# First chunk of a conditioned residual + mixture-of-experts kernel laid out anew on four engines

## What was changed

In the first chunk, the demodulation and time-bias matmuls are issued ahead of the modulated layer instead of inside it, and on VectorE their evacuation comes ahead of xs_lo of chunk 0. The router of chunk 0 comes after unit 0 instead of before it, and TensorE waits for tb_all ahead of unit 1 instead of ahead of unit 0. On VectorE xs_lo of chunk 1 comes before the ranks of chunk 0, and hidden units lie between ranks, residual and gates. On ScalarE xs_hi of chunk 1 comes ahead of unit 0's nonlinearity, and the router's sigmoid and the weight splits are placed between units. GpSimd does w2_lo piece 1, which VectorE did before. On TensorE the router of chunk 1 follows unit 3 instead of unit 2. The later chunks keep their order.

```diff
@@ -262,16 +262,13 @@
                                           start=(c == 0), stop=(c == KC - 1))
                 mm.then_inc(tb16_mm, 1)
 
-            def modulated(k, first=False):
+            def modulated(k):
 
                 cols = [slice(o * P, (o + 1) * P) for o in range(KC)]
                 for c in range(KC):
                     pe.wait_ge(xs_hi_done, KC * k + c + 1)
                     for o in range(KC):
                         high(x2_ps[o][:], w0_hi[:, c, cols[o]], w0_lo[:, c, cols[o]], xs_hi[:, c, :], c == 0)
-                    if first and c == 0:
-                        demodulation()
-                        time_bias()
                     pe.wait_ge(xs_lo_done, KC * k + c + 1)
                     for o in range(KC):
                         mm = low(x2_ps[o][:], w0_hi[:, c, cols[o]], xs_lo[:, c, :], c == KC - 1)
@@ -357,16 +354,30 @@
                     mm = low(out_ps[o][:], w_hi, rhs_lo, u == U - 1)
                 mm.then_inc(second_done[r] if len(blocks) == KC else last_done, 1)
 
-            def chunk(k, par, first=False, last=False):
+            def first_chunk():
+                first_layer(0, 0, 0, True)
+                router(0, 0)
+                pe.wait_ge(tb_all_done, 1)
+                first_layer(1, 0, 0, True)
+                pe.wait_ge(lgT_done, 1)
+                modulated(1)
+                first_layer(2, 0, 0, True)
+                first_layer(3, 0, 0, True)
+                router(1, 1)
+                second_layer(0, 0, True)
+                for u in range(SU, U):
+                    first_layer(u, 0, 0, True)
+                    second_layer(u - LAG, 0, True)
+
...
@@ -380,14 +391,14 @@
 
             pe.wait_ge(zeros_done, 1)
             warm(WARM)
+            demodulation()
+            time_bias()
             pe.wait_ge(w0_lo_done, 1)
-            modulated(0, first=True)
+            modulated(0)
 
             pe.wait_ge(tb_spread_done, 1)
             nc.tensor.matmul(tb_ps, parity_sb, tb_spread[:], start=True, stop=True).then_inc(tb_mm, 1)
-            router(0, 0)
-            pe.wait_ge(tb_all_done, 1)
-            chunk(0, 0, first=True)
+            first_chunk()
             with pe.Fori(0, (CH - 2) // 2) as i:
                 chunk(2 * i + 1, 1)
...
@@ -458,17 +460,39 @@
...
+            def first_chunk():
+                x2_split(0, 0)
+                w1_split(1)
+                scaled_hi(1, 1)
+                nonlinear(0, 0)
+                router_score(0)
+                w2_split(0)
+                nonlinear(1, 0)
+                hidden_hi(0, 0, True)
+                w1_split(2)
+                w1_split(3)
+                hidden_hi(1, 0, True)
+                nonlinear(2, 0)
+                w2_split(1)
+                nonlinear(3, 0)
+                hidden_hi(2, 0, True)
+                router_score(1)
+                for u in range(SU, U):
+                    nonlinear(u, 0)
+                    hidden_hi(u - 1, 0, True)
+                    if u == SU + 1:
+                        w2_split(2)
+                    if u == SU + 2:
+                        x2_split(1, 1)
+
...
@@ -482,18 +506,14 @@
             nc.scalar.activation(w0_hi[:], w0_sb[:], ACT.Copy).then_inc(w0_hi_done, 1)
             act.wait_ge(ys_done, 1)
             scaled_hi(0, 0, first=True)
-            act.wait_ge(w1_in[0], 16)
-            nc.scalar.activation(w1_hi[:, 0, 0], w1_sb[:, 0, 0], ACT.Copy).then_inc(w1_hi_done[0], 1)
             act.wait_ge(demod_in, 1)
             nc.scalar.activation(demod_tmp[:], demod_var[:], ACT.Sqrt).then_inc(demod_root, 1)
-            nc.scalar.activation(w1_hi[:, 0, 1], w1_sb[:, 0, 1], ACT.Copy).then_inc(w1_hi_done[0], 1)
+            act.wait_ge(w1_in[0], 16)
+            for c in range(KC):
+                nc.scalar.activation(w1_hi[:, 0, c], w1_sb[:, 0, c], ACT.Copy).then_inc(w1_hi_done[0], 1)
 
             nc.scalar.activation(score[:, 0, 0:1], comb_pad[:, 0, 0:1], ACT.Sigmoid)
-            x2_split(0, 0)
-            router_score(0)
-            w1_split(1)
-            w2_split(0)
-            chunk(0, 0, first=True)
+            first_chunk()
             with act.Fori(0, (CH - 2) // 2) as i:
                 chunk(2 * i + 1, 1)
...
@@ -625,23 +645,37 @@
...
+            def first_chunk():
+                logits(0)
+                hidden(0, 0, True)
+                scaled_lo(1, 1)
+                ranks(0)
+                hidden(1, 0, True)
+                residual(1, 1)
+                gates(0, True)
+                hidden(2, 0, True)
+                logits(1)
+                hidden(3, 0, True)
+                for u in range(SU, U):
+                    hidden(u, 0, True)
+                    if u == SU:
+                        ranks(1)
+                    if u == SU + 1:
+                        gates(1, False)
+                    if u == SU + 3:
+                        x2_low(1, 1)
+
...
-            def w2_low(j):
-                dve.wait_ge(w2_hi_done[j], 1)
-                V.tensor_tensor(w2_lo[:, j], w2_sb[:, j], f32(w2_hi[:, j]), ALU.subtract).then_inc(w2_lo_done[j], 1)
 
 
             V.memset(out_sb[:, 0, 0:1], 0.0).then_inc(stored, 1)
@@ -671,13 +701,13 @@
             V.tensor_tensor(ys_sq[:], ys[:], ys[:], ALU.mult).then_inc(ys_done, 1)
             dve.wait_ge(w0_hi_done, 1)
             V.tensor_tensor(w0_lo[:], w0_sb[:], f32(w0_hi[:]), ALU.subtract).then_inc(w0_lo_done, 1)
-            scaled_lo(0, 0)
             dve.wait_ge(demod_mm, 1)
             V.tensor_scalar(demod_var[:], demod_ps, L0_EPS, None, ALU.add).then_inc(demod_in, 1)
             dve.wait_ge(tb16_mm, 1)
             full = [B, CH, E]
             V.tensor_tensor(tb_spread[:], of_chunk_sb.unsqueeze(2).broadcast_to(full),
                             tb16_ps.unsqueeze(1).broadcast_to(full), ALU.mult).then_inc(tb_spread_done, 1)
+            scaled_lo(0, 0)
 
             dve.wait_ge(demod_root, 1)
             step(V.reciprocal(demod[:], demod_tmp[:]))
...
@@ -691,8 +721,7 @@
             dve.wait_ge(tb_mm, 1)
             V.tensor_copy(tb_all[:], tb_ps).then_inc(tb_all_done, 1)
             dve.wait_ge(tb_all_done, 1)
-            logits(0)
-            chunk(0, 0, first=True)
+            first_chunk()
             with dve.Fori(0, (CH - 2) // 2) as i:
                 chunk(2 * i + 1, 1)
...
@@ -721,16 +750,23 @@
...
+            def first_chunk():
+                w1_low(1)
+                w2_low(0)
+                low(0, 0)
+                w1_low(2)
+                w1_low(3)
+                low(1, 0)
+                w2_low(1)
+                for u in range(2, U):
+                    low(u, 0)
+                    if u == SU + 2:
+                        w2_low(2)
+
...
@@ -738,9 +774,7 @@
                 pool.wait_ge(w1_hi_done[0], c + 1)
                 G.tensor_tensor(w1_lo[:, 0, c], w1_sb[:, 0, c], f32(w1_hi[:, 0, c]),
                                 ALU.subtract).then_inc(w1_lo_done[0], 1)
-            w1_low(1)
-            w2_low(0)
-            chunk(0, 0, first=True)
+            first_chunk()
             with pool.Fori(0, (CH - 2) // 2) as i:
                 chunk(2 * i + 1, 1)
```

More of the change, by code:

```diff
@@ L358, in second_layer, with chunk @@
                 mm.then_inc(second_done[r] if len(blocks) == KC else last_done, 1)
-            def chunk(k, par, first=False, last=False):
+            def first_chunk():
[12 more added lines that the diff above has]
+                    second_layer(u - LAG, 0, True)
+            def chunk(k, par, last=False):
                 for u in range(U):
-                    first_layer(u, k, par, first)
+                    first_layer(u, k, par, False)
                     if u >= LAG:
-                        second_layer(u - LAG, k, first)
-                    elif not first and u < LAG - 1:
+                        second_layer(u - LAG, k, False)
+                    elif u < LAG - 1:
                         second_layer(u - LAG + U, k - 1, False)
                     if u == 1:
-                        if not first:
-                            second_layer(U - 1, k - 1, False)
+                        second_layer(U - 1, k - 1, False)
                         if not last:
@@ L432, in w1_split @@
                 nc.scalar.activation(w1_hi[:, j], w1_sb[:, j], ACT.Copy).then_inc(w1_hi_done[j], 1)
[L434 to L441, removed]
             def nonlinear(u, k):
@@ L459, in hidden_hi, with chunk @@
                 nc.scalar.activation(hid_hi[:, r, :], hid[:, r, :], ACT.Copy).then_inc(hi_done[r], 1)
-            def chunk(k, par, first=False, last=False):
-                if not first:
-                    hidden_hi(U - 1, k - 1, False)
+            def first_chunk():
[22 more added lines that the diff above has]
+                        x2_split(1, 1)
+            def chunk(k, par, last=False):
+                hidden_hi(U - 1, k - 1, False)
                 if not last:
@@ L467, in chunk @@
                     nonlinear(u, k)
```

(16 more changed lines are left out.)

## What the kernel has to compute

```python
# x: (16, 256, 256), y = t_emb = cond_1024: (16, 256); the tokens are 16*256 = 4096
def modulated(x, y, weight):
    ys = y / sqrt(256)
    d = rsqrt(einsum('bi,io->bo', ys*ys, weight*weight) + 1e-8)      # demodulation
    return einsum('bsi,io->bso', x * ys[:, None, :], weight) * d[:, None, :]

def moe(x, t_emb):                      # x_flat: (4096, 256)
    shared = einsum('nh,dh->nd', silu(x_flat @ sw1.T) * (x_flat @ sw3.T), sw2)      # 512 hidden
    s = sigmoid(x_flat @ router_w.T + t_emb @ router_t_w.T)          # 8 experts
    topk_idx = top_k(s + router_bias, 2)
    gates = s[topk_idx] / (sum(s[topk_idx]) + 1e-9)                  # 1/2 each if the sum is tiny
    combine = sum(gates * one_hot(topk_idx, 8))
    H = gelu(einsum('nd,ehd->enh', x_flat, rw1))                     # 128 hidden each
    routed = einsum('end,ne->nd', einsum('enh,edh->end', H, rw2), combine)
    return (shared + routed) / 3

x = x + modulated(x, cond, w0)
x = x + moe(x, cond)
```

## Where the time went without the edit

| what | value |
|---|---|
| median of three runs | 368.36 us (367.09 to 371.33) |
| the profiled execution's own time | 367.86 us |
| its span | 365.9 us |
| mean granted TensorE clock | 0.991 |
| TensorE busy | 349.6 us (96%) |
| VectorE busy | 216.7 us (59%) |
| ScalarE busy | 161.3 us (44%) |
| GpSimd busy | 146.8 us (40%) |

### Profiler output for the unedited kernel

How to read it: one execution, slowest core, us unless ns; L and a number is a source line. 1 busy time by engine, 2 the same in 40 slices (tenths; PEclk the granted TensorE clock), 3 DMA queues, 4 the chain that set the end, 5 groups by cost and what they waited for, 6 DMA issues and landing times.

```text
span 365.9 us, 4649 instructions
## 1 busy us (share of the span) xinstructions
PE 349.6 (96%) x1601; PEld 279.7 (76%) x1601; DVE 216.7 (59%) x407; ACT 161.3 (44%) x277; POOL 146.8 (40%) x108
## 2 busy tenths in 40 slices
PE   7737999999999999999999999999999999999996
PEld 6525888878888788878888788887888788888884
DVE  4777797566734695556925667345955569234223
ACT  5551464524561454614545245614546145434331
POOL 1280759314551245323453145512453234532451
PEclk9996999999999999999999999999999999999999
DMA  8604304310251005310043103410051100411001
GB/s 286 277 0 146 145 2 174 115 59 0 71 189 66 23 2 173 116 57 0 11 163 116 57 0 113 148 68 17 0 174 57 57 0 10 163 58 60 0 0 57
DMA packets 9164, 29.55 MB, mean 81 GB/s; under 512 B 1216, under 2 KB 1856, under 8 KB 9152
## 3 DMA queue, kind: packets, MB, share of 16 engines
q1 hardware_dynamic: 9008, 29.23, 22.7%
q10 hardware_dynamic: 144, 0.16, 0.1%
HBM read 25.07 MB, written 4.33 MB: 80 GB/s over the span
## 4 chain that ended last, share of the span: by engine, by line
PE 92%; DVE 4%; ACT 2%; DMA 1%; issue 0%; SPq 0%; DVEq 0%; ACTq 0%
PE first_ps L241 16%; PE first_ps L242 16%; PE first_ps L246 16%; PE out_ps L246 12%; PE out_ps L242 12%; PE out_ps L241 12%; PE x_ps L246 2%; PE x_ps L241 2%; PE x_ps L242 2%; DMA x_sb<-in_x_dram 1%; PE x_ps L287 1%; ACT xs_hi L413 1%; DVE s_sel L571 0%; DVE x L525 0%; DVE above L562 0%
## 5 line engine op out<-in xcount | busy, mean ns | idle before, releaser
L713 POOL TENSOR_TENSOR hid_lo<-hid,hid_hi 128x512 fp32r<-128x512 f32 x95 | 131.2, 1385 | 198.6 <-ACT hid_hi L459 198.6
L241 PE MATMUL first_ps<-x_hi,w_hi 128*128 128x512 f32 x256 | 101.6, 397 | 1.1 <-DVE tb_all L692 1.1
L242 PE MATMUL first_ps<-x_hi,w_lo 128*128 128x512 f32 x256 | 100.7, 393 | 0.0
L246 PE MATMUL first_ps<-x_lo,w_hi 128*128 128x512 f32 x256 | 98.1, 393 | 0.0
L615 DVE TENSOR_TENSOR hid<-nonlin,comb_b 128x512 f32<-128x512 f32 x64 | 51.0, 807 | 72.4 <-ACT nonlin L451 60.3
L451 ACT ACTIVATE nonlin<-first_ps 128x512 f32<-128x512 f32 x64 | 38.4, 600 | 93.1 <-PE first_ps L246 93.1
L246 PE MATMUL out_ps<-hid_lo,w_hi 128*128 128x512 f32 x192 | 76.4, 398 | 0.0
L242 PE MATMUL out_ps<-hid_hi,w_lo 128*128 128x512 f32 x192 | 76.0, 396 | 0.0
L241 PE MATMUL out_ps<-hid_hi,w_hi 128*128 128x512 f32 x192 | 75.7, 394 | 0.0
L459 ACT ACTIVATE hid_hi<-hid 128x512 fp32r<-128x512 f32 x96 | 59.9, 624 | 7.2 <-DVE hid L615 7.2
L241 PEld LDWEIGHTS first_ps<-x_hi,w_hi 128*128 128x128 f32 x256 | 48.2, 188 | 13.8 <-issue 1.4
(11 more groups left out here) (73 smaller groups left out, 239.0 us busy)
## 6 DMA issues: line engine op xcount, KB each, us to landing
comb_b<-comb_rows SPq DMA_DIRECT2D x32, 512.0 KB, 4.0
w_sb<-in_w_dram SPq DMA_DIRECT2D x7, 512.0 KB, 8.4
x_sb<-in_x_dram SPq DMA_DIRECT2D x7, 512.0 KB, 4.8
out_dram<-out_sb SPq DMA_DIRECT2D x7, 512.0 KB, 2.6
x_sb<-in_x_dram SPq DMA_DIRECT2D x2, 256.0 KB, 4.5
comb_rows<-combT SPq DMA_DIRECT2D x32, 4.0 KB
w_sb<-in_w_dram SPq DMA_DIRECT2D x1, 256.0 KB, 3.0
out_dram<-out_sb SPq DMA_DIRECT2D x1, 256.0 KB, 2.0
```

The source lines that it names most:

```text
L241: nc.tensor.matmul(out_ap, hi_l, hi_r, start=start, stop=False)
L242: nc.tensor.matmul(out_ap, lo_l, hi_r, start=False, stop=False)
L246: return nc.tensor.matmul(out_ap, hi_l, lo_r, start=False, stop=stop)
L713: G.tensor_tensor(hid_lo[:, r, :], hid[:, r, :], f32(hid_hi[:, r, :]), ALU.subtract).then_inc(lo_done[r], 1)
```

## Measured

Change in run time: +0.41%.

The changed kernel takes 370.21 us (median of 22 runs, 369.02 to 371.54), the kernel before 368.38 us (22 runs beside them): a ratio of 1.0041, 95% interval 1.0023 to 1.0059. It is slower by 0.4%, where 362 us was forecast. The profiled execution took 369.05 us with a span of 367.2 us, against 367.86 and 365.9 us.

A forecast was written before the change was run, and what follows sets the result against it. TensorE, short of inputs early and always busy from about 30 us, was taken to bound the kernel. Savings 8.2 + 1.8 + 1.6 = 11.6 us, less 4 and 1.5, about 6: 368.4 - 6 = 362 us, range 357 to 366.5.

The forecast's parts named there:

- From about 30 us on TensorE is always busy, so what is saved ahead of that should reach the end.: TensorE after about 30 us: time saved earlier was claimed to reach the end; upper bound 11.6 us, net about 6 us.
- The sum: Whole kernel: savings of 8.2 + 1.8 + 1.6 = 11.6 us, less 4 and 1.5 us, giving about 6 us.
- waiting for hidden(1), the residual and gates: New waits in the first chunk for later VectorE results: 1 us or so, 1.5 us in the sum.
- TensorE no longer waits for the time bias (tb_all) ahead of the first layer: Start of TensorE's first layer at 14.58 us: without the tb_all wait it could start about 1.6 us earlier.
- xs_lo of chunk 1 put ahead of the ranks takes away TensorE's 8.2 us wait and 1.8 us of half clock behind it: Modulated layer of chunk 1 on TensorE: 8.2 us of waiting and about 1.8 us lost at clock 0.52 counted as saved.
- VectorE and GpSimd holding each other up: xs_lo and ranks beside the dense GpSimd train: VectorE operations last until GpSimd's end; 2 to 6 us, 4 in the sum.
- The strongest way to the other side: xs_lo pieces and ranks alternate with GpSimd's 2.4 us splits, TensorE idles as before: 368 to 370 us; no separate chance.

## Looking back

### Why the prediction was wrong

The forecast was 362 us, 6 us faster; measured were 370.21 against 368.38 us, 0.4% slower. **The main cause:** VectorE operations on SBUF (those with two SBUF inputs above all) and GpSimd's splits beside them wait for each other, one operation at a time. The change put VectorE's work of chunk 0 into such a stretch, VectorE became the engine that sets the end, and TensorE's head start was lost in a later wait. With four of GpSimd's splits made to write zeros and read nothing, the same order took 362.56 us (ratio to the kernel before 0.981, interval 0.976 to 0.986) instead of 370.21 us: the reads and length of four splits were worth 7.6 us. The kernel before took 368.94 us beside that run, so relieved in this way the new order is 6.4 us faster than the old one.

In the variants of the new order, the span follows the moment at which combT, the router weights of chunk 0, has been written (all in us, one profiled execution each):

| kernel | xs_lo starts | combT written | between | TensorE starts the second layer | span | span less combT |
|---|---|---|---|---|---|---|
| changed kernel | 20.08 | 38.39 | 18.31 | 38.35 | 367.2 | 328.8 |
| GpSimd waits for xs_lo | 19.26 | 37.78 | 18.52 | 36.39 | 366.6 | 328.8 |
| GpSimd waits for the ranks | 20.79 | 37.23 | 16.44 | 29.96 | 366.0 | 328.8 |
| demodulation put back | 20.03 | 38.37 | 18.34 | 37.38 | 367.4 | 329.0 |
| four splits write only | 21.28 | 31.95 | 10.67 | 30.88 | 360.8 | 328.8 |
| w2's piece 2 split early | 21.64 | 42.06 | 20.42 | 38.94 | 369.4 | 327.3 |
| kernel before | after combT | 28.78 | | 39.59 | 365.9 | 337.1 |
| kernel before, xs_lo ahead of the ranks | 22.28 | 31.39 | 9.11 | 39.75 | 366.1 | 334.7 |

TensorE's start of the second layer varies by 8.4 us in the first four rows, and the spans lie between 366.0 and 367.4 us. The clearest pair is the run with GpSimd held back until the ranks and the run with four splits that only write: TensorE starts the second layer at 29.96 and 30.88 us, combT comes at 37.23 and 31.95 us, and the spans are 366.0 and 360.8 us. In the kernel before, combT was early by 9.6 us and TensorE set the end. Executions of one kernel differ by 1.6 to 4.2 us among themselves, so it is this pair and the four equal distances of 328.8 us that carry the reading, and not single differences of a few tenths.

Point by point:

- *"From about 30 us on TensorE is always busy, so what is saved ahead of that should reach the end."* This step failed. The sentence was true of the kernel before, and only because combT came at 28.8 us there. TensorE did arrive at the second layer 1.24 us sooner, then lost 2.5 us near 56 and 61 us waiting for hid_lo (the lo part of the hidden product), behind comb_b (the router weights on all partitions, landed at 45.1 us), the hid products and a late weight split. With GpSimd held back until the ranks were done TensorE arrived even 9.6 us sooner, and the kernel still took 367.91 us. The sum had 1.5 us for later work on VectorE, "waiting for hidden(1), the residual and gates"; no term stood for the router weights coming 9.6 us later to the experts that need them.
- *TensorE no longer waits for the time bias (tb_all) ahead of the first layer, worth 1.6 us.* The first layer started 1.20 us earlier (13.38 against 14.58). About right in kind and size.
- *xs_lo of chunk 1 put ahead of the ranks takes away TensorE's 8.2 us wait and 1.8 us of half clock behind it.* The wait was 5.4 us and the half clock lasted from 24 to 34.5 us: TensorE's busy time rose by 4.7 us. Of the forecast 10 us, about nothing came: from the start of the first layer to the second layer it took 24.97 us, before 25.01 us.
- *VectorE and GpSimd holding each other up, priced at 2 to 6 us, mean 4.* The mechanism was named rightly and the term was mis-sized: xs_lo alone took 8.91 instead of 1.63 us, 7.3 us more, and denom, a gates operation on 128x4 elements, 2.1 us more. The rest of the sum was too high as well: without its 4 us for contention it gives 358.3 us, and with most of the contention gone the kernel took 362.56 us. The strongest way to the other side, xs_lo alternating with the splits one by one and the kernel at 368 to 370 us, is in the main what happened; all times within 1% together had been given a chance of 0.21. That the ranks would alternate too did not occur (2.2 us for the ranks, since GpSimd's train of four operations had ended at 28.7 us); it did once that train was held back until xs_lo was done, and the time was 369.27 us. Nor did TensorE idle as long as before: 5.4 us instead of 8.2.
- Holding GpSimd's train back until the ranks were done moved the same loss to the gates (367.91 us, 0.36% under the kernel before, interval 0.1 to 0.6%). Moving xs_lo alone ahead of the ranks in the kernel before gave 367.76 us, ratio 0.9997 (0.9971 to 1.0023): its wait turned into one for the residual.
- The matmuls of the demodulation, issued earlier in the new order, are no part of the loss: with them put back where they were the kernel took 369.93 us against 370.21.

The Trainium skill states the rule in "SBUF — State Buffer", section "Who interferes with whom": VectorE and GpSimd share a port pair under an exclusive lock, and a VectorE instruction with two SBUF inputs contends with a GpSimd instruction that reads SBUF, not with one that only writes. The trace agrees: beside subtractions a piece of xs_lo lasted until each ended (8.91 us for four), and a hid product that reads PSUM kept its 0.69 us beside a split (at 25.3 us in the run that held the train until the ranks were done). Three ranks operations with two SBUF inputs kept 0.42 us each beside memsets, which only write. The same section counts a one-input tensor_scalar among those that can contend, and the trace agrees: denom took 2.27 us beside a subtraction, and 0.78 us instead of 0.17 beside a memset, until that had ended.

Left open: how the 7.6 us divide between GpSimd's reads and its shorter operations. For the ranks it is the reads (0.42 us each beside memsets); for the gates, held by a memset too, the shorter operation counts, and a run with writes as long as the splits was not tried. Nor was the early split of w2's piece 2 tried together with a train that leaves the gates free.

### What to carry to other kernels

When work is moved ahead on one engine, follow the other results of that engine to their own readers: here the router weights came 9.6 us later, and they, not the freed wait, set the end. VectorE operations that read two SBUF operands and GpSimd operations that read SBUF were to be added up here as if on one engine (four pieces of 0.41 us took 8.91 us); holding the GpSimd train back by a wait only chose which VectorE group paid (370.21, 369.27 and 367.91 us). A tiny operation on 128x4 elements lasted as long as the rest of the GpSimd operation beside it (2.27 us instead of 0.17), so chains of tiny dependent operations are bad neighbours of long splits.

### What the runs showed of the hardware

In a GpSimd train without gaps exactly one VectorE operation passed at each boundary: four xs_lo pieces in 8.91 us beside four GpSimd operations, and four ranks operations in 9.0 us (0.42 us each alone) once the train was held back until xs_lo was done.

The half-rate stretches of TensorE early on differ between executions of the same instructions, and the granted clock of the profile does not always show them. These are two executions with the same order up to here: first the changed kernel, whose 512-column matmuls start 0.43 us apart until 10.3 us,

```profile
8.20 0.63 PE L241 MATMUL x_ps<-xs_hi,w_hi 128*128 128x512 f32 x1
8.62 0.63 PE L242 MATMUL x_ps<-xs_hi,w_lo 128*128 128x512 f32 x1
```

then the one in which GpSimd waits for xs_lo, with 0.23 us.

```profile
6.77 0.39 PE L241 MATMUL x_ps<-xs_hi,w_hi 128*128 128x512 f32 x1
7.00 0.40 PE L242 MATMUL x_ps<-xs_hi,w_lo 128*128 128x512 f32 x1
```

The row of the first for 0 to 10 us has a granted clock of 1.00:

```profile
0.00:10.00 10.00, 8.90 (x38) 8.27 (x39) 4.50 (x13) 6.49 (x12) 2.53 (x7) 1.00 0.82 291
```

The first layer then started at 13.38 and at 12.56 us. Elsewhere the two go together: in the kernel before such matmuls start 0.43 us apart between 29.6 and 33.4 us at a granted clock of 0.52 (the level of 1.2 GHz), and 0.23 us apart from 33.4 us on at 1.00 (2.4 GHz). So the spacing of equal matmuls is taken here as the sign of half rate where the clock column shows none; no third measurement confirms it. These 0.8 us are more than the 0.6 us between the spans of the two kernels (367.2 and 366.6 us).
